# A causal mask moved from TensorE to VectorE in a two-layer transformer kernel

## The chip, the cores and the metric

The kernel runs on the 8 cores of one Trainium2 chip. Each core takes 2 of the 16 sequences and works alone; no core waits for another. The metric is the device time in microseconds of the slowest core. Each core has TensorE (PE, matrix multiplies, with PEld for its weight loads), VectorE (DVE), ScalarE (ACT), GpSimd (POOL) and SyncE (SP, which issues DMAs). The engines run their own queues in order and meet only at semaphores. SBUF is the working memory and PSUM, in 8 banks, takes what TensorE writes.

## What is computed

Two transformer layers over 16 sequences of 512 tokens and 128 features. The change lies in the attention of the first layer: 16 heads with queries and keys of width 64, and a causal mask.

```python
att = jnp.einsum('bhcq,bhCq->bhcC', q, k) / d_query
causal = jnp.arange(T)[:, None] >= jnp.arange(T)[None, :]
att = jnp.where(causal, att, -jnp.inf)
p = jax.nn.softmax(att, axis=-1)
y = jnp.einsum('bhcC,bhCv->bhcv', p, v)
z = jnp.einsum('dvh,bhcv->bcd', W, y) * (math.sqrt(d_embed / d_value) / num_heads)
x = x + z + ffn(xn)          # xn = layernorm(x); ffn: gated, 384 wide
```

The second layer has rotary attention against positional keys and a mixture of 8 experts. It is computed by other code, which the change does not touch.

## The kernel before

**Units.** The first layer's attention runs in 16 units: 2 sequences times 8 pairs of heads. A unit has two halves, j = 0 and 1, one for each head of its pair. The halves are numbered g = 2u + j, from 0 to 31.

**What a half does.** `scores` (lines 719 to 741, TensorE) multiplies queries by keys into PSUM. Queries are tiled in four blocks of 128 rows, and block i needs only the keys 0 to 128(i+1), so the four score blocks are 128, 256, 384 and 512 columns wide. In each block all columns but the last 128 are allowed by the mask; the last 128 columns are a triangle. After the products (two 16-bit matmuls, three in unit 0) a further matmul of `identb` with the 128x128 tile `causal` adds -1e30 above that triangle's diagonal (line 739). `maxima` (line 924, VectorE) takes the negated row maximum of each block into `neg_max`. `exponentials` (line 843, ScalarE) writes exp(score - maximum) into `prob` and its row sum into `total` through `accum_out`. `normalise` (lines 930 and 934, VectorE) inverts the four sums and scales the four blocks. `turn` (line 755, TensorE) transposes the blocks into PSUM, `copy_turned` (line 854, ScalarE) copies them out.

**What a unit does with both halves.** `weigh_values` (line 767, TensorE) multiplies by the values into the bank `mix_bank`; `y_high` (line 862, ScalarE) and `y_low` (line 939, VectorE) split the result into two 16-bit halves; `project_out` (line 780, TensorE) multiplies by W, and `add` (line 947, VectorE) adds it to x. `project_values` (line 715, TensorE) makes the values of a unit in the same `mix_bank`, so it waits until `y_low` of the unit before has read that bank.

**Order.** Each engine's order is written out by hand. For unit u it is

- TensorE: scores(u,0), project_out(u-2), turn(u-1,1), query and key projection (line 701), scores(u,1), weigh_values(u-1), turn(u,0), projection, project_values(u);
- VectorE: maxima(u,0), low half of the projection (line 915), add(u-2), normalise(u,0), maxima(u,1), low half of the projection, y_low(u-1), normalise(u,1);
- ScalarE: copy of the values (line 869), exponentials(u,0), copy_turned(u-1,1), high half of the projection (line 834), exponentials(u,1), y_high(u-1), copy_turned(u,0), high half of the projection.

The maxima and the exponentials go in three groups, `SHARE = ((3,), (2, 0), (1,))`: the semaphores `s_ready`, `max_done` and `exp_done` step once for block 3, once for blocks 2 and 0 together, once for block 1. The score banks are not doubled: scores of half g wait for the exponentials of half g - 1, group by group.

**Beside it.** Some units carry a piece of the first layer's feed-forward of the first sequence, of the normalisation or of the second layer's queries (class `Beside`), on TensorE, ScalarE and VectorE. GpSimd splits weights meanwhile, and from the first half of unit 13 on it prepares the second layer's queries (lines 1843 to 1876).

**Constants.** At the start GpSimd fills `ident` and `causal`, cuts the triangle, and casts `ident` to two more types (`constants`, lines 454 to 466). TensorE starts with 56 matmuls on `identb` as a warm-up (line 168), then turns the first normalised tokens (line 586).

Of the kernel before, what the change touches and what calls it, by code (L numbers as in the profile page):

```python
# [98 lines left out]
def build(nc, dram, out):  # L99
    c = Core()  # L100
    c.dram, c.out = dram, out
    with ExitStack() as ctx:
        def sb(name, shape, dt=F32):
# [4 lines left out]
        c.ident = sb("ident", [P, P])  # L108
        c.ident16 = sb("ident16", [P, P], F16)
        c.identb = sb("identb", [P, P], BF16)  # L110
        c.causal = sb("causal", [P, P], BF16)
        c.bo = sb("bo", [P, D])
        c.rot = sb("rot", [P, 2, NB, DH])
        c.keys = sb("keys", [P, GH, 2, SEQ], F16)
# [17 lines left out]

        c.act_gate = [sb(f"act_gate{k}", [P, SEQ]) for k in range(NHID)]
        c.product = [sb(f"product{k}", [P, SEQ]) for k in range(NHID)]
        c.hidden = [[[sb(f"hidden{j}_{k}_{n}", [P, SEQ], F16) for n in ("hi", "lo")] for k in range(NHID)]
                    for j in range(2)]

        c.q, c.rotated, c.crossed = (sb(n, [P, NB, H, DH]) for n in ("q", "rotated", "crossed"))
        c.packed_max = sb("packed_max", [P, NG, NB, GH, STRIP], F16)
# [187 lines left out]
class Weights:  # L327
# [126 lines left out]
    def constants(self, pool):  # L454

        c, ready = self.c, self.ident_ready
        pool.memset(c.ident[:, :], 0.0).then_inc(ready, 1)
        pool.memset(c.causal[:, :], 0.0).then_inc(ready, 1)
        pool.wait_ge(ready, 2)
        pool.affine_select(out=c.ident[:, :], in_=c.ident[:, :], compare_op=ALU.not_equal, fill=1.0,  # L460
                           base=0, pattern=[[-1, P]], channel_multiplier=1).then_inc(ready, 1)
        pool.affine_select(out=c.causal[:, :], in_=c.causal[:, :], compare_op=ALU.is_ge, fill=MASKED,
                           base=0, pattern=[[-1, P]], channel_multiplier=1).then_inc(ready, 1)
        pool.wait_ge(ready, 4)
        pool.tensor_copy(c.identb[:, :], c.ident[:, :]).then_inc(ready, 1)
        pool.tensor_copy(c.ident16[:, :], c.ident[:, :]).then_inc(ready, 1)
# [149 lines left out]
class Attention0:  # L616
# [100 lines left out]
        mm.then_inc(self.val_ready, 1)  # L717

    def scores(self, pe, unit, j):
        c, u = self.c, unit.number  # L720
        g = 2 * u + j
        if g == 0:
            pe.wait_ge(c.weights.ident_ready, 5)
        if u == 0:
            pe.wait_ge(self.first_lo, 2 * j + 2)
            (q_hi, q_lo), (k_hi, k_lo) = (self.first_halves(2 * j + n) for n in range(2))
            products = [(q_hi, k_hi), (q_hi, k_lo), (q_lo, k_hi)]
        else:

            pe.wait_ge(self.moved[j], 16 * self.MOVES * u)  # L730
            products = [(self.query[j], self.key[j][:, n]) for n in range(2)]
        for k, blocks in enumerate(self.SHARE):

            wait(pe, self.exp_done, 3 * (g - 1) + k + 1)
            for i in blocks:
                for n, (query, key) in enumerate(products):
                    pe.matmul(self.place[i], query[:, i * P:(i + 1) * P], key[:, 0:(i + 1) * P],  # L737
                              start=n == 0, stop=False)
                mm = pe.matmul(self.place[i][:, i * P:(i + 1) * P], c.identb[:, :], c.causal[:, :],  # L739
                               start=False, stop=True)  # L740
            mm.then_inc(self.s_ready, 1)

    def turn(self, pe, unit, j, k):
# [93 lines left out]
    def exponentials(self, act, unit, j, k):  # L837
# [3 lines left out]
        act.wait_ge(self.max_done, 3 * g + k + 1)  # L841
        for i in self.SHARE[k]:
            op = act.activation(self.prob[j][i][:, :], self.place[i], ACT.Exp, bias=self.neg_max[j][:, i:i + 1],  # L843
                                accum_out=self.total[j][:, i:i + 1])
        op.then_inc(self.exp_done, 1)

    def copy_turned(self, act, unit, j, k):
# [70 lines left out]

    def maxima(self, dve, unit, j):
        g = 2 * unit.number + j  # L920
        for k, blocks in enumerate(self.SHARE):
            dve.wait_ge(self.s_ready, 3 * g + k + 1)
            for i in blocks:
                op = dve.tensor_reduce(self.neg_max[j][:, i:i + 1], self.place[i], AX_X, ALU.max, negate=True)  # L924
            op.then_inc(self.max_done, 1)

    def normalise(self, dve, unit, j):
# [1016 lines left out]
```

## Time and profile before

The median of three runs is 402.80 us (402.79 to 402.82). The profiled execution took 402.25 us; its span on the slowest core, from the first to the last instruction, is 400.1 us, and the other 2.15 us lie around it.

| Engine | busy us | share of the span | instructions |
|---|---|---|---|
| PE | 367.7 | 92% | 2978 |
| DVE | 302.9 | 76% | 735 |
| ACT | 278.5 | 70% | 637 |
| POOL | 144.3 | 36% | 185 |

The first layer's attention takes the stretch from about 19 to 200 us. Busy shares are unions of instruction times. Neighbours on one engine overlap in the record (a matmul's fill, an operation's way out), so the distance from one start to the next is what an operation really costs its engine. Shares over the whole span mix stages; for a wait one has to look at the order of starts in one unit.

### The profile page before, as it was taken

What the parts mean: (1) busy time and instruction counts of PE and PEld (TensorE: products, weight loads), DVE (VectorE), ACT (ScalarE), POOL (GpSimd) and SP (SyncE); (2) the same over time, 40 slices, a digit from 0 to 9 for tenths busy, and PEclk for the clock granted to TensorE, in tenths of its full rate; (3) what the DMA queues carried; (4) which work ended last, traced back from release to release, by engine and by line L of the source; (5) the groups of instructions that cost most, each with busy time, mean ns of one, the idle gap of its engine ahead of it and who ended that gap; (6) DMA issues with size and microseconds to landing.
All of it is one profiled execution on the core that took longest, in us unless ns stands there. A gap on an engine that the chain in (4) does not pass through costs nothing.

```text
span 400.1 us, 8452 instructions; the slowest of 8 cores (398.1 to 400.1 us)
## 1 busy us (share of the span) xinstructions
PE 367.7 (92%) x2978; PEld 214.3 (54%) x2978; DVE 302.9 (76%) x735; ACT 278.5 (70%) x637; POOL 144.3 (36%) x185
## 2 busy tenths in 40 slices
PE   5889999999999999967988798899999989999995
PEld 5546676667777667646634333233333325666663
DVE  3488888888887988896589988998787614666665
ACT  1259898999887888837846666667767685655562
POOL 1413451155333373680082257110000004465651
PEclk9699999999999999996999999999999999999999
DMA  4615555565444443311000000000000000000000
GB/s 101 221 42 120 131 134 128 130 131 121 97 108 89 93 94 80 79 41 39 3 0 2 0 2 0 2 0 2 0 2 0 2 0 2 2 0 29 2 2 26
DMA packets 15209, 20.57 MB, mean 51 GB/s; under 512 B 2752, under 2 KB 9152, under 8 KB 15168
## 3 DMA queue, kind: packets, MB, share of 16 engines
q1 hardware_dynamic: 15024, 19.78, 21.2%
q8 instruction: 24, 0.39, 0.4%
q10 hardware_dynamic: 144, 0.26, 0.3%
q14 instruction: 17, 0.14, 0.1%
HBM read 7.71 MB, written 0.52 MB: 21 GB/s over the span
## 4 chain that ended last, share of the span: by engine, by line
PE 68%; DVE 22%; ACT 5%; issue 3%; DMA 1%; DVEq 0%; ACTq 0%
PE psum L1019 11%; PE psum L755 7%; DVE at_neg_max L1760 7%; PE psum L737 7%; PE psum L767 6%; PE psum L1572 6%; PE psum L1546 5%; PE psum L1030 5%; DVE at_prob L934 4%; PE psum L1559 4%; PE psum L701 4%; DVE at_neg_max L924 3%; PE psum L715 3%; ACT at_prob L843 3%; PE psum L780 2%
## 5 line engine op out<-in xcount | busy, mean ns | idle before, releaser
L1760 DVE TENSOR_REDUCE at_neg_max<-psum 128x1 f32<-128x512 f32 x128 | 83.5, 685 | 15.7 <-PE psum L1546 15.6
L843 ACT ACTIVATE at_prob<-psum,at_neg_max 128x512 f32<-128x512 f32 (+3 forms) x128 | 65.7, 526 | 25.4 <-DVE at_neg_max L924 25.3
L1711 ACT ACTIVATE at_probT<-psum 128x1024 f32<-128x1024 f32 x64 | 62.6, 1022 | 28.4 <-PE psum L1559 28.1
L924 DVE TENSOR_REDUCE at_neg_max<-psum 128x1 f32<-128x512 f32 (+3 forms) x128 | 53.9, 482 | 6.9 <-PE psum L739 6.7
L1546 PE MATMUL psum<-keys,qT 128*128 128x512 f16 x128 | 46.8, 384 | 8.4 <-DVE at_neg_max L1760 7.3
L1086 POOL TENSOR_TENSOR hidden_lo<-product,hidden_hi 128x512 f16<-128x512 f32 x33 | 37.6, 1157 | 39.5 <-ACT hidden_hi L1075 39.2
L934 DVE TENSOR_SCALAR at_prob<-at_prob,at_inv_total 128x128 f32<-128x128 f32 (+3 forms) x128 | 47.4, 433 | 1.1
L737 PE MATMUL psum<-at_key,at_query 128*128 128x128 f16 (+7 forms) x256 | 47.3, 305 | 0.2 <-DVE at_key L910 0.2
L854 ACT ACTIVATE at_probT<-psum 128x512 f32<-128x512 f32 (+3 forms) x128 | 45.8, 463 | 0.2
L755 PE MATMUL psum<-ident,at_prob 128*128 128x128 f32 x320 | 41.5, 276 | 3.3 <-DVE at_prob L934 3.2
L1559 PE MATMUL psum<-at_qmT,keys 128*128 128x512 f16 x128 | 37.8, 380 | 2.1 <-ACT at_qmT L1678 1.1
L767 PE MATMUL psum<-at_probT,at_val 128*64 128x512 f32 (+3 forms) x256 | 38.0, 439 | 0.2
L755 PEld LDWEIGHTS psum<-ident,at_prob 128*128 128x128 f32 x320 | 34.4, 141 | 6.7 <-DVE at_prob L934 4.0
L1546 PEld LDWEIGHTS psum<-keys,qT 128*128 128x128 f16 x128 | 11.5, 96 | 48.7 <-DVE at_neg_max L1760 43.9
L1093 DVE TENSOR_TENSOR product<-act_gate,psum 128x512 f32<-128x512 f32 x35 | 24.0, 686 | 13.4 <-PE psum L1019 8.5
L1572 PE MATMUL psum<-at_probT,val 128*32 128x512 f32 x256 | 33.5, 603 | 0.0
L1056 ACT ACTIVATE act_gate<-psum 128x512 f32<-128x512 f32 x32 | 19.1, 596 | 18.8 <-PE psum L1019 18.7
L767 PEld LDWEIGHTS psum<-at_probT,at_val 128*64 128x64 f32 x256 | 17.0, 136 | 21.0 <-issue 16.9
L739 PE MATMUL psum<-causal,identb 128*128 128x128 bf16 x128 | 27.0, 223 | 0.0
L737 PEld LDWEIGHTS psum<-at_key,at_query 128*128 128x128 f16 (+1 forms) x256 | 20.5, 99 | 11.3 <-issue 1.5
L843 ACT ACTIVATION_READ_ACCUMULATOR at_prob<-psum,at_neg_max 128x1 f32 x128 | 26.0, 203 | 0.0
L1115 DVE SCALAR_TENSOR_TENSOR x<-psum,dense_w,x 128x128 f32<-128x128 f32 x64 | 18.0, 344 | 8.5 <-PE psum L1030 8.4
(240 smaller groups left out, 796.3 us busy)
## 6 DMA issues: line engine op xcount, KB each, us to landing
at_key<-at_halves SPq DMA_DIRECT2D x60, 128.0 KB, 2.4
at_query<-at_halves SPq DMA_DIRECT2D x60, 64.0 KB, 2.0
loaded_moe<-in_moe SPq DMA_DIRECT2D x4, 512.0 KB, 4.4
loaded_moe_down<-in_moe_down SPq DMA_DIRECT2D x2, 512.0 KB, 5.8
keys<-in_keys SPq DMA_DIRECT2D x4, 256.0 KB, 3.9
loaded_qk<-in_qk SPq DMA_DIRECT2D x3, 256.0 KB, 7.8
x<-in_L_attn_x SPq DMA_DIRECT2D x2, 256.0 KB, 6.0
loaded_v<-in_v SPq DMA_DIRECT2D x1, 512.0 KB, 5.8
```

The lines of the kernel that those rows point to most:

```text
L737: pe.matmul(self.place[i], query[:, i * P:(i + 1) * P], key[:, 0:(i + 1) * P], start=n == 0, stop=False)
L755: mm = pe.transpose(bank[:, at + (i - kb) * P:at + (i - kb + 1) * P], self.prob[j][i][:, kb * P:(kb + 1) * P], self.c.ident[:, :])
L767: mm = pe.matmul(self.mix_bank[j * DQ:(j + 1) * DQ, kb * P:SEQ], self.val[:, kb, j * DQ:(j + 1) * DQ], self.probT[j][kb][:, :], start=kb = ...
L843: op = act.activation(self.prob[j][i][:, :], self.place[i], ACT.Exp, bias=self.neg_max[j][:, i:i + 1], accum_out=self.total[j][:, i:i + 1])
L854: op = act.activation(self.probT[j][kb][:, :], bank[:, at:at + SEQ - kb * P], ACT.Copy)
L924: op = dve.tensor_reduce(self.neg_max[j][:, i:i + 1], self.place[i], AX_X, ALU.max, negate=True)
L934: op = dve.tensor_scalar(prob, prob, self.inv_total[j][:, i:i + 1], None, ALU.mult)
L1546: pe.matmul(self.max_bank[n % 2], self.qT[:, g, t * P:(t + 1) * P], self.c.keys[:, s, 0, :], start=True, stop=True).then_inc(self.max_scor ...
L1559: mm = pe.matmul(self.s_bank[half][:, n * SEQ:(n + 1) * SEQ], self.c.keys[:, s, 1, key * P:(key + 1) * P], self.qmT[group % 2][:, :], star ...
L1572: mm = pe.matmul(self.y_bank[s * STRIP:(s + 1) * STRIP, :], self.val[:, key, g * GH + s, :], self.probT[group % 2][:, s, key, :], start=ke ...
L1711: act.activation(self.probT[group % 2][:, s, 2 * half:2 * half + 2, :].rearrange("p k t -> p (k t)"), self.s_bank[half], ACT.Exp, scale=RO ...
L1760: dve.tensor_reduce(self.neg_max[group % 2][:, t, s:s + 1], self.max_bank[n % 2], AX_X, ALU.max, negate=True).then_inc(self.max_done, 1)
```

## The change

The mask matmul goes. The tile `causal` becomes 512 columns wide: zeros, and in its last 128 columns the triangle of -1e30. VectorE's maximum becomes one call that reads a score block from PSUM and the last 128(i+1) columns of `causal` from SBUF, writes -(score + mask) back into the score block in place, and reduces it by minimum (starting from 1e30) into `neg_max` through an `accum_out`. The value in `neg_max` is the same as before. ScalarE's exponential reads the negated scores with a scale of -1. The wait for the constants moves from TensorE to VectorE. To make room, one of two sets of `hidden` tiles loses a tile that no instruction used.

```diff
-        c.causal = sb("causal", [P, P], BF16)
+        c.causal = sb("causal", [P, SEQ], BF16)
...
-        c.hidden = [[[sb(f"hidden{j}_{k}_{n}", [P, SEQ], F16) for n in ("hi", "lo")] for k in range(NHID)]
-                    for j in range(2)]
+        c.hidden = [[[sb(f"hidden{j}_{k}_{n}", [P, SEQ], F16) for n in ("hi", "lo")] for k in range(n_hid)]
+                    for j, n_hid in enumerate((NHID, NFH))]
...
-        pool.affine_select(out=c.causal[:, :], in_=c.causal[:, :], compare_op=ALU.is_ge, fill=MASKED,
+        pool.affine_select(out=c.causal[:, SEQ - P:SEQ], in_=c.causal[:, SEQ - P:SEQ], compare_op=ALU.is_ge, fill=MASKED,
...
     def scores(self, pe, unit, j):
-        c, u = self.c, unit.number
+        u = unit.number
         g = 2 * u + j
-        if g == 0:
-            pe.wait_ge(c.weights.ident_ready, 5)
...
                 for n, (query, key) in enumerate(products):
-                    pe.matmul(self.place[i], query[:, i * P:(i + 1) * P], key[:, 0:(i + 1) * P],
-                              start=n == 0, stop=False)
-                mm = pe.matmul(self.place[i][:, i * P:(i + 1) * P], c.identb[:, :], c.causal[:, :],
-                               start=False, stop=True)
+                    mm = pe.matmul(self.place[i], query[:, i * P:(i + 1) * P], key[:, 0:(i + 1) * P],
+                                   start=n == 0, stop=n == len(products) - 1)
...
             op = act.activation(self.prob[j][i][:, :], self.place[i], ACT.Exp, bias=self.neg_max[j][:, i:i + 1],
-                                accum_out=self.total[j][:, i:i + 1])
+                                scale=-1.0, accum_out=self.total[j][:, i:i + 1])
...
     def maxima(self, dve, unit, j):
         g = 2 * unit.number + j
+        if g == 0:
+            dve.wait_ge(self.c.weights.ident_ready, 4)
         for k, blocks in enumerate(self.SHARE):
             dve.wait_ge(self.s_ready, 3 * g + k + 1)
             for i in blocks:
-                op = dve.tensor_reduce(self.neg_max[j][:, i:i + 1], self.place[i], AX_X, ALU.max, negate=True)
+                mask = self.c.causal[:, SEQ - (i + 1) * P:SEQ]
+                op = dve.tensor_tensor_reduce(out=self.place[i], in0=self.place[i], in1=mask, scale=-1.0, scalar=-MASKED,
+                                              op0=ALU.add, op1=ALU.min, accum_out=self.neg_max[j][:, i:i + 1])
             op.then_inc(self.max_done, 1)
```

## Rows read from the trace of the kernel before

**Rows 1.** Windows, one unit each: us, busy by engine (count), clock, DMA

```profile
104.83:114.77 9.94, 9.94 (x95) 6.92 (x92) 8.32 (x23) 8.84 (x29) 3.55 (x4) 1.00 0.44 100
...
sum 137.76, PE 136.82 PEld 94.71 DVE 117.83 ACT 121.94 POOL 57.88; mean PE 10.52 PEld 7.29 DVE 9.06 ACT 9.38 POOL 4.45
```

**Rows 2.** Chain that ended last, window 104.8 to 114.8 us: shares by line

```profile
by line: PE psum L755 23.4%; PE psum L767 23.1%; PE psum L737 21.7%; PE psum L701 12.9%; PE psum L715 8.1%; PE psum L780 6.7%; PE psum L739 4.5%
```

**Rows 3.** Timeline of PE around unit 8: start us, us, instruction

```profile
104.17 0.22 PE L715 MATMUL psum<-VT_hi,xT_hi 128*128 128x128 f16 x1
...
104.83 0.59 PE L737 MATMUL psum<-at_key,at_query 128*128 128x512 f16 x2
...
114.08 0.23 PE L715 MATMUL psum<-VT_hi,xT_hi 128*128 128x128 f16 x1
...
114.77 0.59 PE L737 MATMUL psum<-at_key,at_query 128*128 128x512 f16 x2
```

**Rows 4.** Timeline of DVE around unit 8: start us, us, instruction [idle before]

```profile
103.12 0.69 DVE L939 TENSOR_TENSOR at_yT_lo<-psum,at_yT_hi 128x512 f16<-128x512 f32 x1 [0.90 <-ACT at_yT_hi L862]
...
105.52 1.69 DVE L924 TENSOR_REDUCE at_neg_max<-psum 128x1 f32<-128x512 f32 x4 [0.29 <-PE psum L739]
...
107.72 0.68 DVE L947 SCALAR_TENSOR_TENSOR x<-psum,x 128x512 f32<-128x512 f32 x1
108.49 0.18 DVE L930 RECIPROCAL at_inv_total<-at_total 128x4 f32<-128x4 f32 x1
...
109.89 1.68 DVE L924 TENSOR_REDUCE at_neg_max<-psum 128x1 f32<-128x512 f32 x4
...
113.34 0.69 DVE L939 TENSOR_TENSOR at_yT_lo<-psum,at_yT_hi 128x512 f16<-128x512 f32 x1 [1.17 <-ACT at_yT_hi L862]
```

**Rows 5.** Timeline of ACT around unit 8: start us, us, instruction [idle before]

```profile
106.31 0.69 ACT L843 ACTIVATE at_prob<-psum,at_neg_max 128x512 f32<-128x512 f32 x1 [0.68 <-DVE at_neg_max L924]
106.90 0.19 ACT L843 ACTIVATION_READ_ACCUMULATOR at_prob<-psum,at_neg_max 128x1 f32 x1
106.99 0.57 ACT L843 ACTIVATE at_prob<-psum,at_neg_max 128x384 f32<-128x384 f32 x1
...
110.67 0.69 ACT L843 ACTIVATE at_prob<-psum,at_neg_max 128x512 f32<-128x512 f32 x1 [0.42 <-DVE at_neg_max L924]
...
112.70 0.61 ACT L862 ACTIVATE at_yT_hi<-psum 128x512 f16<-128x512 f32 x1
```

**Rows 6.** Waits from 30 to 197 us: total us, times, longest

```profile
PEld psum L715 <- DVE at_yT_lo L939: 7.6, 11, 3.0
```

**Rows 7.** Groups by form, DVE, 40 to 230 us: busy us, mean ns | idle

```profile
L924 DVE TENSOR_REDUCE at_neg_max<-psum 128x1 f32<-128x512 f32 x28 | 19.2, 686 | 6.1 <-PE psum L739 5.9
...
L1251 DVE TENSOR_TENSOR product<-act_gate,psum 128x512 f32<-128x512 f32 x3 | 2.0, 677 | 0.0
```

**Rows 8.** Timeline of DVE at the start: two small operations in a row

```profile
7.32 0.17 DVE L534 TENSOR_TENSOR norm_means<-norm_stats 128x4 f32<-128x4 f32 x1
7.40 0.16 DVE L535 TENSOR_TENSOR norm_t<-norm_stats 128x4 f32<-128x4 f32 x1
```

**Rows 9.** Groups by form, ACT, 40 to 230 us: busy us, mean ns | idle

```profile
L843 ACT ACTIVATE at_prob<-psum,at_neg_max 128x384 f32<-128x384 f32 x28 | 16.0, 573 | 0.4 <-DVE at_neg_max L924 0.4
...
L1231 ACT ACTIVATE act_gate<-psum 128x512 f32<-128x512 f32 x3 | 1.8, 592 | 0.0
```

**Rows 10.** Chain of waits in the first 40 us: start us, us, what

```profile
20.17 0.16 PE psum L739
```

**Rows 11.** Timeline of PE at the start: first turn of the tokens

```profile
11.57 1.12 PE L586 MATMUL psum<-ident,norm_normed 128*128 128x128 f32 x4 [3.56 <-DVE norm_normed L579]
```

**Rows 12.** Timeline of POOL, 163 to 196 us: first and last of its work

```profile
163.66 1.80 POOL L1843 MEMSET packed<- 128x2048 f16 x1 [3.55 <-DVE at_prob L934]
...
175.19 3.98 POOL L1876 TENSOR_TENSOR packed_max<-packed,zero 128x1536 f16<-128x1536 f16 x2
```

**Rows 13.** Timeline of DVE, 163 to 196 us: normalisation of unit 14's first half

```profile
174.61 4.84 DVE L934 TENSOR_SCALAR at_prob<-at_prob,at_inv_total 128x128 f32<-128x128 f32 x4
```

## The prediction

> **What bounds the kernel now.** The windows come first, one for each of units 1 to 13: TensorE's record covers 136.82 of their 137.76 us [rows 1], and in the chain of waits through unit 8 every piece is TensorE's [rows 2]. That reads like a kernel bound by TensorE, in which each removed matmul is a gain. A covered record says only that TensorE was never idle longer than a matmul's fill, so I looked next at the three timelines of one plain unit, and at what each start follows.
>
> Unit 8 goes from scores to scores in 114.77 - 104.83 = 9.94 us [rows 3]. Through it runs a ring of dependencies:
>
> - scores of half 0 start at 104.83, VectorE's maxima at 105.52 (after idling on the mask matmul): 0.69 [rows 3, 4];
> - ScalarE's exponentials start at 106.31, 0.79 later, after idling 0.68 on VectorE [rows 5];
> - VectorE's reciprocal starts at 108.49, 2.18 later, when the fourth exponential is out; maxima of half 1 at 109.89, after the normalisation: 1.40 [rows 4];
> - exponentials of half 1 at 110.67, 0.78 later, again after idling on VectorE; then y_high at 112.70, with no idle time ahead of it: 2.03 [rows 5];
> - y_low at 113.34, 0.64 later [rows 4]; project_values at 114.08, 0.74 later; the next scores at 114.77: 0.69 [rows 3].
>
> The sum is 9.94, the whole unit, and no step has slack worth naming. So the unit is held by a ring over three engines, and TensorE happens to be nearly full as well. How general is that? The weight loads of project_values wait for y_low 11 times [rows 6]; of the 15 units that have a y_low ahead of them, 4 don't wait. The row before one of these four shows their slack: y_low ends at 103.12 + 0.69 = 103.81, project_values starts at 104.17 [rows 3, 4], so, less the 0.05 that the handover takes in unit 8 (114.03 to 114.08), 0.31 us. These are units held by TensorE.
>
> **What goes: 128 mask matmuls.** Line 739 has 4.5% of the 10.0 us of chain in unit 8, over 8 instances: 0.056 us each, 0.45 us a unit [rows 2]. In the ring only one of them counts, the one behind block 3 of half 0, since in half 1 VectorE comes later than the scores: -0.055 a unit. The other seven shorten TensorE's queue, and that is worth something only where TensorE holds the unit. In unit 0 the four masks of half 0 take 0.16 us each, and they stand on the chain [rows 10]: -0.64 once.
>
> **What comes: a dearer maximum.** The old reduction of 512 columns takes 686 ns, and the nearest operation with two inputs, one of them in PSUM, 677 ns [rows 7]. I take the main pass as no dearer. No row shows VectorE writing 512 columns into PSUM, or an accum_out on VectorE. ScalarE's exponential has one: a second row of 0.19 us follows each, and the next exponential starts 0.09 us after that row [rows 5]. VectorE's smallest operations start 0.08 us apart (7.32, 7.40) and last 0.17 [rows 8]. So the extra cost e of one maximum lies between 0 (result written with the operation) and 0.17 (a small operation that nothing overlaps); I take 0.08, which both the start distances of VectorE and of ScalarE's second row give. The Trainium skill speaks against the change here: "VectorE: DVE Perf Modes", in "Two Vector instructions with no wait between them", says that a Vector operation that also writes out its accumulator is two instructions, the main one and an accumulator read. It names no price there; with it e = 0 would be excluded, and without it the kernel would gain. No VectorE row here shows it yet.
>
> **Where e falls.** The exponential of block 3 starts after one maximum: +e. The second one needs three maxima (blocks 3, 2 and 0); today VectorE hands them over just in time: ScalarE idles 0.4 us in 28 instances ahead of that exponential [rows 9]. So it comes 3e later. The last needs four maxima but has two exponentials of cover. Half 0 thus ends 3e later, half 1 another 3e: 6e = 0.48 a unit. Queued behind the maxima on VectorE, the low half of the projection and add end at 107.72 + 0.68 = 108.40, 0.09 before the reciprocal [rows 4]; they move by 4e = 0.32, so by 0.23 past it, which the 0.24 from ScalarE covers. Above e = 0.09 this queue is the later one. In half 1 VectorE idles 1.17 us ahead of y_low [rows 4], which hides the same 4e.
>
> A unit held by the ring so changes by 6 x 0.08 - 0.055 = +0.425 us. A unit held by TensorE spends its slack first: 0.425 - 0.31 = +0.115.
>
> **The rest.** The wider memset: GpSimd's row of 2048 columns takes 1.80 us [rows 12], so 384 more columns cost an estimated 0.34 us (nothing to 0.7) ahead of the warm-up; behind the warm-up TensorE idles 3.56 us [rows 11], which hides it; without that cover it would be the 0.34. The moved wait asks for constants that are long there: nothing. The scale of -1 sits in the same instruction: a scaled copy of 512 columns takes 592 ns [rows 9], an unscaled one 0.61 us [rows 5], so nothing in either direction (0.02 an exponential at most). The dropped hidden tile has no instruction.
>
> One stretch absorbs its delay. GpSimd starts at 163.66 on a release from VectorE and works until 175.19 + 3.98 = 179.17; the normalisation of unit 14's half 0, stretched to 4.84 us, ends at 179.45, right behind it [rows 12, 13]. Both ends of that stretch move together, so one of the 15 rounds of the ring adds nothing.
>
> **Sum.** 15 rounds from unit 0 to unit 15; one absorbed, 4 with slack, 10 held by the ring: 10 x 0.425 + 4 x 0.115 - 0.64 = +4.07 us. The profiled execution took 402.25; 406.3 on its scale. The median of the runs is 0.55 above it: **406.9 us**. In terms of e the sum is 84e - 2.65 us, so the change breaks even at e = 0.032.
>
> **Rivals.**
>
> - *The accumulator is free* (the other side). The reduction's result leaves with the main pass, e = 0. Then the mask matmuls decide: -0.055 in ten rounds, -0.365 in four (TensorE's 0.45 less would allow more, the ring doesn't), -0.64 at the start: -2.65, 400.2 us. For it: the old reduction also writes one column per row and costs no second row. Against it: ScalarE's second row. It decides below e = 0.03.
> - *TensorE holds the layer*, as the chain says: 16 x 0.45 = -7.1, 395.7 us. It needs 0.45 us of slack in every round, and 11 of 15 have none to show.
> - *The accumulator read waits for the main pass to leave*: e = 0.17, a small operation in full. Then VectorE's queue is the later path in half 0 (4e - 0.09 = 0.59 against 0.51): 84 x 0.17 - 2.65 + 14 x 0.08 = +12.7, 415.5 us.
> - *Writing PSUM halves the pace*: the maxima take as long again, 2 x 1.68 = 3.36 a unit, and VectorE, 8.32 busy of 9.94 [rows 1], becomes the bound at some 12.3: +33, about 436 us. Only the missing row speaks for it.
>
> **How the numbers follow.** Forecast (e from 0.05 to 0.12, 404 to 410 us) 0.58; read that waits 0.16; half pace 0.03; free accumulator 0.12; TensorE alone 0.04; between (e from 0.022 to 0.041, within 0.8 us) 0.07. Half pace and the upper end of the waiting read (together 0.09) lie above 414, the two gains below 402 hold about 0.1 after their upper edge: range 401.8 to 414.0. A difference under 0.2% (0.8 us) can't be told from none here. Faster 0.16, same 0.07, slower 0.77.
>
> **What the profile after would show.** Right: no line 739; 128 short rows of VectorE beside the maxima, each followed 0.08 later by the next start; plain units of some 10.35 us; TensorE idle ahead of project_values, released by y_low, in all units but a few, and its record no longer covering the windows; 0.16 us of idle time ahead of ScalarE's second exponential; the stretch from GpSimd's start to its end unchanged. Wrong: plain units below 9.9 us, or maxima of one row each; or a second exponential that doesn't wait, which would leave 5e - 0.09 = 0.31 of the 0.48 us (VectorE's queue in half 0, one maximum in half 1).

## The result, and the profile after

The changed kernel takes 404.57 us (median; 404.36 to 404.74) against 402.79 for the kernel before, measured side by side: ratio 1.0047, 95% interval 1.0032 to 1.0062. It is slower by 1.8 us. The forecast was slower by 4.1 us, 406.9. The direction is right and the time lies in the range, but less than half of the forecast loss came. (Some executions here run with half of the cores at a lower clock and take several per cent longer; the medians and ratios below are of the others.)

The page of the changed kernel (its profiled execution took 404.37 us): the slowest core's span, then busy time, share of the span and instructions by engine.

```profile
span 402.6 us, 8324 instructions; the slowest of 8 cores (399.5 to 402.6 us)
...
PE 364.9 (91%) x2850; PEld 206.9 (51%) x2850; DVE 308.6 (77%) x863; ACT 281.1 (70%) x637; POOL 144.6 (36%) x185
```

TensorE has 128 instructions less, VectorE 128 more: each maximum is now two. In its groups by form (line, operation, shapes, count; busy us, mean ns; idle before), 40 to 230 us, the main pass and the read of its accumulator are separate:

```profile
L923 DVE CUSTOM_DVE_ANT_0 psum<-psum,causal 128x512 f32<-128x512 f32 x28 | 19.4, 694 | 4.8 <-PE psum L735 4.8
L923 DVE CUSTOM_DVE_ANT_0 psum<-psum,causal 128x384 f32<-128x384 f32 x28 | 16.7, 596 | 0.1
L923 DVE DVE_READ_ACCUMULATOR2_ANT at_neg_max<- 128x1 f32 x112 | 15.7, 140 | 0.0
```

The main pass of 512 columns takes 694 ns, the old reduction 686 [rows 7]. The read takes 140 ns. What that costs in time, VectorE's timeline of unit 8 shows, half 0 (start us, us, instruction):

```profile
106.78 0.70 DVE L923 CUSTOM_DVE_ANT_0 psum<-psum,causal 128x512 f32<-128x512 f32 x1
107.39 0.14 DVE L923 DVE_READ_ACCUMULATOR2_ANT at_neg_max<- 128x1 f32 x1
107.39 0.60 DVE L923 CUSTOM_DVE_ANT_0 psum<-psum,causal 128x384 f32<-128x384 f32 x1
107.91 0.14 DVE L923 DVE_READ_ACCUMULATOR2_ANT at_neg_max<- 128x1 f32 x1
107.91 0.33 DVE L923 CUSTOM_DVE_ANT_0 psum<-psum,causal 128x128 f32<-128x128 f32 x1
...
108.54 0.69 DVE L911 SCALAR_TENSOR_TENSOR at_halves<-psum,at_halves 128x512 f16<-128x512 f32 x1
```

A read's row starts in the same instant as that of the next pass; the two lie side by side. The four maxima take 108.54 - 106.78 = 1.76 us from the first start to what follows; the old four took 1.60, reckoned the same way. ScalarE's timeline of the same unit gives the exponentials, the first two of half 0 and the first of half 1:

```profile
107.63 0.69 ACT L839 ACTIVATE at_prob<-psum,at_neg_max 128x512 f32<-128x512 f32 x1 [0.69 <-DVE at_neg_max L923]
108.22 0.19 ACT L839 ACTIVATION_READ_ACCUMULATOR at_prob<-psum,at_neg_max 128x1 f32 x1
108.39 0.58 ACT L839 ACTIVATE at_prob<-psum,at_neg_max 128x384 f32<-128x384 f32 x1
...
112.15 0.69 ACT L839 ACTIVATE at_prob<-psum,at_neg_max 128x512 f32<-128x512 f32 x1 [0.48 <-DVE at_neg_max L923]
```

TensorE's timeline has this unit's scores, project_values and the next unit's scores:

```profile
106.14 1.25 PE L735 MATMUL psum<-at_key,at_query 128*128 128x512 f16 x8
...
115.66 0.23 PE L715 MATMUL psum<-VT_hi,xT_hi 128*128 128x128 f16 x1 [0.16 <-DVE at_yT_lo L939]
...
116.33 1.25 PE L735 MATMUL psum<-at_key,at_query 128*128 128x512 f16 x8
```

| term, unit 8, half 0 | before [rows 3 to 5] | after | change |
|---|---|---|---|
| scores to maxima | 0.69 | 106.78 - 106.14 = 0.64 | -0.05 |
| maxima to first exponential | 0.79 | 107.63 - 106.78 = 0.85 | +0.06 |
| first to second exponential | 0.68 | 108.39 - 107.63 = 0.76 | +0.08 |
| second exponential to reciprocal | 1.50 | 109.90 - 108.39 = 1.51 | +0.01 |
| the whole unit | 9.94 | 116.33 - 106.14 = 10.19 | +0.25 |

(The starts are rounded; by the ruler below such a round, from one unit to the next, costs 0.27.) Half 1 has the same three additions (from 111.30, 112.15 and its second exponential at 112.91), and no saving. TensorE now idles 0.16 us ahead of project_values, where it idled for nothing before.

Over longer stretches I use one ruler: the end of the normalisation of half 0 (line 934), from unit 1 to unit 13, twelve rounds of the ring. The window of that stretch on the slowest core of the changed kernel (us; busy by engine; clock; DMA):

```profile
36.02:165.98 129.96, 125.74 (x1060) 82.05 (x1060) 113.99 (x386) 114.46 (x346) 51.36 (x70) 1.00 0.47 107
```

The same window of the kernel before:

```profile
35.77:163.60 127.83, 127.35 (x1157) 88.61 (x1158) 109.46 (x290) 112.49 (x346) 51.43 (x70) 1.00 0.49 110
```

TensorE's record covered all but 0.5 us of it before; now 4.2 us are open. In the mean of the eight cores the twelve rounds went from 127.86 to 129.97, +2.10; the cores of each kernel agree within 0.1. The forecast for these twelve was 8 x 0.425 + 4 x 0.115 = 3.86. Round by round (slowest cores; 1 to 2 first, 12 to 13 last): +0.27, +0.27, +0.16, +0.27, +0.07, +0.15, -0.03, +0.27, +0.06, +0.36, +0.27, 0.00.

### The profile page after: what moved, and what is told of

It is laid out like the page before. It is cut to its first block, busy times and chain, and to the rows that moved or that the text cites. A ratio compares the mean times of both kernels' runs of the same rounds, so it can differ in the third digit from the quotient of the medians.

```text
span 402.6 us, 8324 instructions; the slowest of 8 cores (399.5 to 402.6 us)
## 1 busy us (share of the span) xinstructions
PE 364.9 (91%) x2850; PEld 206.9 (51%) x2850; DVE 308.6 (77%) x863; ACT 281.1 (70%) x637; POOL 144.6 (36%) x185
## 4 chain that ended last, share of the span: by engine, by line
PE 55%; DVE 29%; ACT 10%; issue 4%; DMA 1%; ACTq 0%; DVEq 0%
PE psum L1019 11%; DVE at_prob L934 7%; ACT at_prob L839 7%; DVE at_neg_max L1760 7%; PE psum L1572 6%; PE psum L1546 5%; PE psum L1030 5%; DVE psum L923 5%; PE psum L1559 4%; PE psum L735 4%; PE psum L763 3%; PE psum L751 3%; PE psum L701 2%; PE psum L715 2%; DVE at_yT_lo L939 2%
## 5 line engine op out<-in xcount | busy, mean ns | idle before, releaser
L923 DVE CUSTOM_DVE_ANT_0 psum<-psum,causal 128x512 f32<-128x512 f32 (+3 forms) x128 | 59.0, 521 | 6.7 <-PE psum L735 6.5
L735 PE MATMUL psum<-at_key,at_query 128*128 128x128 f16 (+7 forms) x256 | 43.0, 310 | 0.3 <-ACT at_prob L839 0.2
L1572 PE MATMUL psum<-at_probT,val 128*32 128x512 f32 x256 | 33.5, 603 | 0.0
L735 PEld LDWEIGHTS psum<-at_key,at_query 128*128 128x128 f16 (+1 forms) x256 | 22.5, 101 | 18.3 <-issue 2.2
L1019 PE MATMUL psum<-xT_hi,moe_hi 128*128 128x512 f16 x64 | 24.3, 379 | 0.0
```

The costliest lines, as they stand in the source:

```text
L735: mm = pe.matmul(self.place[i], query[:, i * P:(i + 1) * P], key[:, 0:(i + 1) * P], start=n == 0, stop=n == len(products) - 1)
L923: op = dve.tensor_tensor_reduce(out=self.place[i], in0=self.place[i], in1=mask, scale=-1.0, scalar=-MASKED, op0=ALU.add, op1=ALU.min, accu ...
L1019: mm = pe.matmul(bank, self.weights[w][:, e, m, k * P:(k + 1) * P], x[a], start=n == 0, stop=n == 2)
L1572: mm = pe.matmul(self.y_bank[s * STRIP:(s + 1) * STRIP, :], self.val[:, key, g * GH + s, :], self.probT[group % 2][:, s, key, :], start=ke ...
```

## The experiments

Each kernel ran beside the kernel before, on the same chip; runs of different times are compared by their ratios to it. "Twelve rounds" is the ruler above, mean of eight cores: 127.86 before, 129.97 changed.

**The matmuls go, nothing comes.** In the kernel before (cut; the products' last matmul now closes each block):

```diff
-                mm = pe.matmul(self.place[i][:, i * P:(i + 1) * P], c.identb[:, :], c.causal[:, :],
-                               start=False, stop=True)
...
```

> The kernel before without its 128 mask matmuls; the old reduction stays, so the attention is not causal. Measure: the 12 rounds from the end of the normalisation in unit 1 (half 0) to that in unit 13, 127.86 us before and 129.97 after on the mean of the cores. Theory A (a ring over three engines holds most units; only the mask behind block 3 of half 0 lies in it): a round in the ring loses 0.055 us, a round that TensorE holds loses its slack of 0.31 on top, so 8 x 0.055 + 4 x 0.365 = 1.9 us less, 126.0; time 400 us. Theory B (TensorE holds the layer): 0.45 us in each of the 12 rounds, 5.4 us less, 122.5; time 396 us.

Measured 402.01 us, ratio 0.9983 (0.9971 to 0.9994); twelve rounds 127.27, -0.6. TensorE lost some 5 us of matmuls in that stretch and 0.6 came back. Five of the ring's eight rounds gained 0.05 to 0.06 each, as forecast. The round from unit 3 gained nothing: the maxima of unit 4 start right behind VectorE's normalisation, so no mask matmul lies in the path there. The rounds from units 10 and 11 changed by -0.11 and +0.17: GpSimd normalises tokens and splits weights there, and with the shifted times unit 11's normalisation on VectorE took 1.27 us instead of 1.33 in half 0, and 1.57 instead of 1.28 in half 1, where its rows overlap GpSimd's. The four "TensorE-held" rounds gained 0.38 together, about 0.10 each and not 0.365. The waits of TensorE's weight loads, 60 to 130 us (line, waited for: total us, times, longest), have a line there that the kernel before lacks:

```profile
PEld psum L1188 <- ACT at_probT L852: 1.0, 3, 0.3
```

The feed-forward piece (L1188 here, L1190 in the other two) waits for ScalarE's copies of the transposes. So these four units, too, hang on a ring: exponentials of half 0, the copies behind them, the feed-forward piece in the same bank, weigh_values and TensorE's queue behind it, up to the next scores. In the kernel before, TensorE and this ring were nearly tied: in unit 6 the copies end at 88.02 and the feed-forward piece starts at 88.13, right behind the scores. Theory B falls.

**Both masks.** The changed kernel, with the mask matmuls kept (cut):

```diff
+                mm = pe.matmul(self.place[i][:, i * P:(i + 1) * P], c.identb[:, :], c.causal[:, SEQ - P:SEQ],
+                               start=False, stop=True)
...
```

> The changed kernel with the 128 mask matmuls put back as well (the mask is added twice), so only the price of VectorE's new operation stands against the kernel before. Theory A (the price is latency in the ring: 0.065 us at the first maximum and 0.155 at the first three, in each half): 0.31 us in each round that the ring holds, nothing in the four that have 0.31 us of slack: 8 x 0.31 = 2.5 us over the 127.86 of before, 130.3; unit 8 at 10.25. Theory C (what costs is VectorE's total time, 0.15 us a half, 0.30 a unit, in every unit): 12 x 0.30 = 3.6 us, 131.5, the four TensorE-held units growing too.

Measured 406.9 us (two executions at 408.3, two at 405.5), ratio 1.0104 (1.0065 to 1.0143); twelve rounds 130.57. The two halves of the change add up: 130.57 + 127.27 - 127.86 = 129.98, the changed kernel's 129.97. VectorE's part alone is +2.71, TensorE's -0.6. That they agree to 0.01 is partly luck: the -0.6 contains the 0.17 beside GpSimd, which the changed kernel doesn't have. Theory A came near (130.3), but not by its own account: the eight ring rounds took 2.2 of the 2.71, two of them only 0.16 and 0.08, and the four others, where it had nothing, took 0.11 to 0.14 each. Theory C, 0.30 in every round, falls.

**The mask without the accumulator.** In the changed kernel (cut; with no maximum computed, the exponential subtracts 0 and its scale is +1 again):

```diff
-                op = dve.tensor_tensor_reduce(out=self.place[i], in0=self.place[i], in1=mask, scale=-1.0, scalar=-MASKED,
-                                              op0=ALU.add, op1=ALU.min, accum_out=self.neg_max[j][:, i:i + 1])
+                op = dve.tensor_tensor(self.place[i], self.place[i], mask, ALU.add)
...
```

> The changed kernel with a plain two-input add of the mask into PSUM in place of the reducing operation: no accumulator, no maximum; the exponential takes a constant 0 for the maximum and a scale of +1. Theory A (the accumulator read is the price: 0.14 us of latency behind each pass, and it takes the first three maxima 0.155 us longer): distances from one pass's start to the next fall back to those of the old reduction (0.60, 0.47, 0.20, 0.33 us), the first exponential starts 0.79 us after the first pass instead of 0.85, the second 0.68 after the first; the 12 rounds take what they take without the mask, about 126.0. Theory D (the pass that writes 128 to 512 columns into PSUM is itself slower): distances stay 0.61, 0.52, 0.25, 0.38 and the second exponential still comes 0.10 us late or more; 12 rounds near 128.5.

Measured 402.62 us, ratio 0.9987 (0.9974 to 1.0); twelve rounds 127.39, against 127.27 with no mask at all. (126.0 was missed for the reason just found: both theories had the four units wrong.) Groups by form, VectorE, 40 to 230 us:

```profile
L923 DVE TENSOR_TENSOR psum<-psum,causal 128x512 f32<-128x512 f32 x28 | 19.4, 694 | 5.3 <-PE psum L735 5.2
L923 DVE TENSOR_TENSOR psum<-psum,causal 128x384 f32<-128x384 f32 x28 | 15.5, 555 | 0.2 <-PE psum L735 0.2
```

VectorE's timeline of one half in this kernel:

```profile
106.11 1.69 DVE L923 TENSOR_TENSOR psum<-psum,causal 128x512 f32<-128x512 f32 x4
107.72 0.68 DVE L911 SCALAR_TENSOR_TENSOR at_halves<-psum,at_halves 128x512 f16<-128x512 f32 x1
```

Four additions with two inputs, written back to PSUM, take 1.61 us, as the four old reductions did; with the accumulator 1.76. So the second input and the write cost nothing, and the price comes with the accumulator: 0.01 us behind the first pass, 0.05 behind each of the others, and 0.06 more until the first exponential starts. This run takes out the minimum together with the read. That it is the read rests on the rows: the first pass, which starts beside no read, lasts 694 ns in both kernels; the pass of 384 columns, which starts beside one, lasts 596 ns with it and 555 without.

**Fewer maxima ahead of the second exponential.** The changed kernel, blocks in groups of one, one and two; block 0 moves to the bank of block 1 (cut):

```diff
-    SHARE = ((3,), (2, 0), (1,))
+    SHARE = ((3,), (2,), (1, 0))
...
```

> The changed kernel with the blocks regrouped: groups (3), (2), (1, 0) in place of (3), (2, 0), (1), block 0 moved to block 1's bank. The second exponential then waits for two maxima, not three. Theory A (the handover of the second exponential holds the ring): it starts 0.68 us after the first instead of 0.76, 0.08 less in each half; in half 0 the reciprocal can gain at most what VectorE's queue ahead of it allows (add ends 0.08 before it), so 0.13 to 0.17 us a round in the ring, 8 rounds: 1.0 to 1.4 us less than the 129.97 of the changed kernel, 128.6 to 129.0. Theory C (VectorE's total time): the work is the same, 129.97 stays.

The twelve rounds come out at 128.81 as theory A said. ScalarE's timeline of unit 8:

```profile
107.98 0.70 ACT L839 ACTIVATE at_prob<-psum,at_neg_max 128x512 f32<-128x512 f32 x1 [0.73 <-DVE at_neg_max L923]
...
108.66 0.57 ACT L839 ACTIVATE at_prob<-psum,at_neg_max 128x384 f32<-128x384 f32 x1
```

The second exponential follows in 0.68 us again. But the time is 404.73, ratio 1.0045 (1.0028 to 1.0062): nothing of the 1.2 us reached it. On four cores, the slowest among them, the stretch behind unit 15 took 209.7 us where it takes 208.4 in the changed kernel; there the granted clock was half for a stretch at about 226 to 232 us. Windows of 225 to 234 us on the slowest cores, of this kernel and of the changed one:

```profile
225.00:234.00 9.00, 7.44 (x31) 2.37 (x30) 7.48 (x23) 5.15 (x7) 5.04 (x16) 0.81 0.00 0
225.00:234.00 9.00, 7.21 (x42) 2.58 (x39) 8.70 (x29) 5.19 (x8) 4.42 (x15) 1.00 0.00 0
```

That fits the other executions too: in five of the seven of this kernel the slowest core's mean clock was 0.970, in the five of the changed kernel 0.974 to 0.979.

**The same regrouping in the kernel before.**

```diff
-    SHARE = ((3,), (2, 0), (1,))
+    SHARE = ((3,), (2,), (1, 0))
...
```

> The kernel before with the regrouping alone: groups (3), (2), (1, 0). Theory A (the second exponential waits only where three maxima come later than the first exponential ends; with the old reduction they come just in time, 0.4 us of idle time in 28 instances): at most 0.015 us a half, so the 12 rounds stay at 127.86 within 0.3. Rival E (regrouping is worth 0.08 us a half whatever the operation, for instance by the other bank of block 0): 127.86 - 1.15 = 126.7.

402.45 us, ratio 0.9998 (0.9989 to 1.0007), twelve rounds 127.92. The regrouping is worth something only where the accumulator makes the maxima late.

**The old way for the widest block.** Regrouped, and block 3 of units 1 to 15 masked by matmul and reduced as before:

```diff
+    def by_matmul(u, i):
+        return u > 0 and i == 3
...
+                if self.by_matmul(unit.number, i):
+                    op = dve.tensor_reduce(self.neg_max[j][:, i:i + 1], self.place[i], AX_X, ALU.max, negate=True)
+                    continue
...
```

> The changed kernel, regrouped, with block 3 of units 1 to 15 masked and reduced the old way (mask matmul, TENSOR_REDUCE); blocks 2, 1 and 0, and all of unit 0, keep the new operation. Theory A (only the first exponential and the handover of the second lie in the ring; both are then as before): 12 rounds near the 127.86 of before, 127.6 to 128.2 (VectorE's queue ahead of the reciprocal gets 0.13 longer against 0.09 of slack); the end of the normalisation in unit 0 keeps its 0.83 us gain over before; time 402.0 to 402.8. Theory C (VectorE's total time holds the layer): three of four extra costs stay, 12 x 0.22 us over before, 130.5.

402.88 us, ratio 1.0008 (0.999 to 1.0025); twelve rounds 128.14, as theory A said. The three terms of the ring are back at their old values, and by the ratios (1.0008 against 1.0047) the time falls some 1.6 us below the changed kernel's: here the 1.8 us of the rounds do reach the time. But the start keeps its gain as well (scores to the end of the first normalisation 6.76 us; 7.62 before), and against the kernel before the time, forecast at 402.0 to 402.8, shows none of that 0.86. In the profiled execution, one of the two longest, all eight cores show the half clock in unit 1, six of them for 6.8 us, and two again at 226 to 232 us.

**Loosening the second ring.** The changed kernel, with the transposes of the feed-forward's bank made and copied first, and the feed-forward piece waiting for that copy alone:

```diff
-    TURNS = (((0, 0),), ((1, 0), (3, 3 * P)), ((2, 0),))
+    TURNS = (((2, 0),), ((0, 0),), ((1, 0), (3, 3 * P)))
...
-            pe.wait_ge(c.attention0.pT_copied, 6 * u + 3 * window)
+            pe.wait_ge(c.attention0.pT_copied, 6 * u + 3 * window - 2)
...
```

> The changed kernel with the three groups of transposes in another order: the one in PSUM bank 7, which the feed-forward pieces of units 5, 6, 7 and 9 need, is copied out first instead of last, and those pieces wait for that copy alone. TensorE's work is the same. Theory A (a second ring holds these rounds: exponentials of half 0, ScalarE's copies of the transposes, the feed-forward piece, weigh_values, y_high): the piece starts up to 0.3 us earlier in each of the four rounds, until the first ring or TensorE holds them: units 5, 6 and 9 shrink from 11.12, 11.26 and 11.97 us by 0.2 to 0.4 each, the 12 rounds from 129.97 to 128.6 to 129.3. Rival (TensorE's own work holds these rounds, as the forecast had it): no change, 129.97.

407.12 us, ratio 1.0117 (1.0097 to 1.0137); twelve rounds 130.65: neither theory. y_high did come 0.13 earlier in units 5 and 6 and 0.21 in unit 9, reckoned from the scores, so the copies held it. But the transposes into that bank now stand first and wait for the feed-forward's previous result to be read out; waits of TensorE's matmuls, 60 to 130 us:

```profile
PE psum L751 <- DVE product L1251: 1.0, 3, 0.3
```

project_values starts 0.29 us later behind y_low in units 5, 6 and 7. In units 3 and 12, where that bank holds turned tokens, the transposes wait the same way (0.6 us, for line 596), and it starts 0.50 later. The order before had hidden this.

**Both of the last two,** the widest block the old way and the other order of the transposes (cut):

```diff
+        return u > 0 and i == 3
...
+    TURNS = (((2, 0),), ((0, 0),), ((1, 0), (3, 3 * P)))
```

> The mixed kernel (block 3 of units 1 to 15 masked the old way, the rest the new way, blocks regrouped) together with bank 7 copied out first. If the first ring is back at its old length and the second ring is gone, the four rounds with feed-forward pieces keep TensorE's relief of up to 0.3 us each: 12 rounds 126.6 to 127.3 against 127.86 of before, and the 0.83 us at the start: 401.0 to 402.0 us. If the rivals hold in either part, 402.5 to 404.

405.15 us, ratio 1.0059 (1.0045 to 1.0073), twelve rounds 128.83: the same new wait. Missed, for the reason above.

**The new maximum in unit 0 alone.** Units 1 to 15 masked by matmul and reduced as before (cut):

```diff
+                if unit.number > 0:
+                    op = dve.tensor_reduce(self.neg_max[j][:, i:i + 1], self.place[i], AX_X, ALU.max, negate=True)
+                    continue
...
```

> The new maximum only in unit 0, where it takes 0.83 us off the start; units 1 to 15 masked and reduced the old way. Both theories: scores to the end of the first normalisation in unit 0 6.8 us (before 7.62), the 12 rounds from unit 1 to unit 13 as before, 127.9. Theory A (the start's gain stays): the stretch from that end to the same end in unit 1 stays between 8.8 and 9.7 us, and the time is 0.8 below the kernel before, 402.0 us. Theory L (the gain is given back to TensorE's clock): most cores show a granted clock of one half for 6.8 us in unit 1, as in the changed kernel and in the mixed one, the stretch takes 10.3 to 10.9 us there, and the time is 402.6 to 403.2.

402.77 us, ratio 1.0011 (1.0001 to 1.0022): theory L, though its low clock is shorter than forecast on most cores. The start took 6.76 us, twelve rounds 127.88, and unit 0 to unit 1 took 9.6 to 11.1 us over the cores (8.8 to 10.4 before). All eight cores show the half clock there, three for 6.8 us and five for 3.4; in the kernel before seven show it, for 3.4 us, and the slowest doesn't. Window of that stretch on the slowest core (the third figure from the end is the granted clock):

```profile
25.73:36.86 11.13, 9.95 (x62) 7.01 (x62) 8.44 (x32) 8.41 (x27) 3.55 (x4) 0.69 0.40 88
```

A mean of 0.69 over 11.13 us is (1 - 0.69) x 11.13 / 0.5 = 6.9 us at the lower level, 1.2 GHz. TensorE's timeline of the changed kernel, whose slowest core has the same stretch at half clock, shows what came before it there:

```profile
25.14 1.31 PE L751 MATMUL psum<-ident,at_prob 128*128 128x128 f32 x10 [1.53 <-DVE at_prob L934]
27.59 0.59 PE L701 MATMUL psum<-xT_hi,QK_hi 128*128 128x512 f16 x1 [1.13 <-DVE at_halves L911]
```

It idled 1.53 and 1.13 us; the granted clock is 1.00 up to 26.7 us, within the second of these idle times, and 0.50 from 26.8 to 33.5. The projection's matmul then takes 0.59 us, later in the same timeline 0.38. In the kernel before the idle times there were 0.83 and 0.97: the mask matmuls had filled the rest. Idle time of this size doesn't settle it alone: one core of the changed kernel kept the full clock.

**The same with TensorE kept busy.** The kernel just shown with 36 matmuls without use, into banks that stand free there:

```diff
+        if g == 0:
+            for _ in range((22, 0, 14)[k]):
+                pe.matmul(bank[:, 0:P], self.c.identb[:, :], self.c.identb[:, :], start=True, stop=True)
```

> The kernel with the new maximum in unit 0 alone, and 22 more matmuls without use ahead of unit 0's first transposes, where TensorE idles 1.53 us in the changed kernel, and 14 ahead of that unit's last transposes of half 0. If the idle time is what brings the low clock of unit 1 (theory L): no half clock between 24 and 35 us on most cores, unit 0 to unit 1 in some 8.8 us, time 401.6 to 402.1 us. If the low clock comes from something else: as without these matmuls, or up to 0.8 us later.

401.40 us, ratio 0.9973 (0.9961 to 0.9986): faster than the kernel before, the only version here that is so by more than the 0.2%. TensorE's timeline on the slowest core:

```profile
24.83 1.40 PE L749 MATMUL psum<-identb 128*128 128x128 bf16 x22
26.43 1.09 PE L759 MATMUL psum<-ident,at_prob 128*128 128x128 f32 x8 [0.20 <-DVE at_prob L945]
27.35 0.94 PE L749 MATMUL psum<-identb 128*128 128x128 bf16 x14
```

The window from unit 0 to unit 1 there:

```profile
26.37:35.33 8.96, 8.10 (x78) 6.02 (x79) 8.35 (x31) 8.19 (x27) 3.56 (x4) 1.00 0.43 93
```

The granted clock is 1.00, and the stretch takes 8.95 to 8.97 us on all eight cores. In the twelve executions the slowest core's mean clock was 0.982 or 0.983, in the twelve without these matmuls 0.974 to 0.979.

**The same matmuls in the changed kernel.**

```diff
+            for _ in range((22, 0, 14)[k]):
+                pe.matmul(bank[:, 0:P], self.c.identb[:, :], self.c.identb[:, :], start=True, stop=True)
```

> The changed kernel with the same 36 matmuls without use in unit 0. Theory L: unit 0 to unit 1 falls from 10.9 us on six cores to some 9.1 on all, and the time from 404.57 to 402.8 to 403.6 us: about half of the measured loss would be the clock's and not the rounds'. Otherwise 404.4 to 405.

403.99 us, ratio 1.0038 (1.0023 to 1.0053). Unit 0 to unit 1 is 9.07 us on all eight cores, as theory L said; but the time, expected 1.0 to 1.8 lower, gave back 0.6 by the medians and 0.4 by the ratios, less than the intervals can tell apart. On its slowest core the half clock appeared later instead, at about 229 to 232 us, and the stretch behind unit 15 took 209.8.

**And in the kernel before,** 10 and 14 of them:

```diff
+            for _ in range((10, 0, 14)[k]):
+                pe.matmul(bank[:, 0:P], self.c.identb[:, :], self.c.identb[:, :], start=True, stop=True)
```

> The kernel before with 10 matmuls without use ahead of unit 0's first transposes (TensorE idles 0.83 us there) and 14 ahead of the last ones of half 0. Theory L: unit 0 to unit 1, 8.8 to 10.4 us over the cores before, falls to some 8.8 on all; the slowest core of the profiled execution had no half clock there, so the time falls little, to 402.0 to 402.8 us. Otherwise no change, 402.6 to 403.0.

402.05 us, ratio 0.9989 (0.9979 to 0.9998); unit 0 to unit 1 8.8 us on all eight cores. In the three kernels with these matmuls none of 24 cores shows the half clock between 20 and 35 us; in the one with the new maximum in unit 0 alone and without them, all eight do. Between these three, the start's worth can be read without the low clock of unit 1: 402.05 - 401.40 = 0.65, and the change's as a whole: 403.99 - 402.05 = +1.94, with the late half clock of the changed kernel's slowest core in it.

## Why the prediction was right in direction and too large

**Right: the ring.** Plain units are held by the ring over three engines, not by TensorE, though its record was full. Without the mask matmuls five of the ring's eight rounds gained 0.05 to 0.06, the 0.055 of the forecast, and the five microseconds of TensorE's time that they took were worth 0.6. The rival "TensorE holds the layer" (395.7; its 16 x 0.45 is 7.2 and not 7.1) falls.

**Right: a price of the accumulator.** The free accumulator (400.2), the read that waits in full (415.5) and the half pace (436) all fall. The sentence of the Trainium skill, in "VectorE: DVE Perf Modes", "Two Vector instructions with no wait between them", that such an operation is two instructions, agrees with the trace: VectorE has 128 instructions more, and the 112 reads in the stretch above take 140 ns each.

**Wrong, first term: the size of e.** This is the step that failed first: the mechanism came, at two thirds of its price. "I take 0.08", six times a unit, 0.48. I had reasoned that a small operation pushes its successor by the distance between two starts. The read's row starts together with the next pass and delays it by 0.01 to 0.05. What is measured per half: +0.065 to the first exponential, +0.085 more to the second, +0.01 to the reciprocal, together 0.16, so 0.32 a unit where 0.48 stood. (The steps are from the starts with one more digit, equal in all plain units.) A round of the ring costs 0.32 - 0.055 = +0.265 and not 0.425. Over the eight ring rounds of the ruler that is 8 x 0.16 = 1.28 of the 1.74 by which the forecast for the twelve was too high (3.86 against 2.12 on the slowest cores).

**Wrong, second term: which rounds.** "10 held by the ring, 4 by TensorE with 0.31 of slack."

- Two of the ring rounds are shielded, 0.16 and 0.00 instead of 0.265 (from units 3 and 12). In both units ScalarE copies the next normalised tokens just ahead of the exponentials of half 1, and that copy ends later than the maxima. ScalarE's timeline of the changed kernel, unit 3:

```profile
57.23 0.60 ACT L591 ACTIVATE xT_hi<-psum 128x512 f16<-128x512 f32 x1 [0.26 <-PE psum L586]
57.73 0.68 ACT L839 ACTIVATE at_prob<-psum,at_neg_max 128x512 f32<-128x512 f32 x1
```

  No idle time stands ahead of the exponential: the delay of that half, 0.16, is swallowed. In the round from 3 to 4 the mask matmul isn't in the path either, as said, so nothing is gained there: 0.265 - 0.16 + 0.055 = 0.16. In unit 13 the second exponential of half 0 isn't late, so the round from 12 to 13 adds nothing. Together 0.37.

- The four others are held by the second ring through ScalarE's copies. In it half 1's exponentials don't count, only half 0's: -0.055 + 0.16, less 0.03 to 0.04 of slack in TensorE's order. They added 0.07, 0.15, -0.03 and 0.06, together 0.25 where 4 x 0.115 = 0.46 stood (unit 7's normalisation of half 0 took 1.36 us instead of 1.28, which moves 0.08 from the third of them to the second). My 0.31 of slack was half the truth: y_low left that much room, but the room was not TensorE's to give. In the changed kernel the feed-forward piece starts behind the copies (waits of TensorE's weight loads, 60 to 130 us):

```profile
PEld psum L1190 <- ACT at_probT L850: 1.0, 3, 0.3
```

  The room ahead of project_values is still there, in unit 6 94.22 - (93.16 + 0.69) = 0.37 less the handover of 0.05 (timelines of VectorE and TensorE):

```profile
93.16 0.69 DVE L939 TENSOR_TENSOR at_yT_lo<-psum,at_yT_hi 128x512 f16<-128x512 f32 x1 [0.69 <-ACT at_yT_hi L858]
94.22 0.22 PE L715 MATMUL psum<-VT_hi,xT_hi 128*128 128x128 f16 x1
```

- Against these, 0.09 in unit 11 is a normalisation that ran longer while GpSimd worked too (1.42 us, 1.33 before). The parts make 1.28 + 0.37 + 0.21 - 0.09 = 1.77; the difference was 1.74.

**The start.** Forecast -0.64; scores to the end of the first normalisation went from 7.62 to 6.79, -0.83, on every core. The four masks were worth more than 0.16 each: from the first scores of unit 0 to the projection behind them TensorE took 21.95 - 19.36 = 2.59 us, and now 20.03 - 18.30 = 1.73. But what they leave behind is idle time, and in the changed kernel's profiled execution six cores paid for it with a half clock of 6.8 us in unit 1 (unit 0 to unit 1 10.9 us, 9.07 with the holes filled). The prediction had no such rival.

**Wrong, third term: one more round.** After unit 13 the forecast had one round absorbed and one held by the ring, 0.425. The first did add nothing (15.85 us in both kernels; the stretched normalisation ends right behind GpSimd again). The second, from unit 14 to 15, didn't grow either: 12.29 us on the slowest core, 12.33 before. Both kernels have 6.8 us of half clock in it, so what it costs at full clock is not shown, nor why it didn't grow.

**Sum without the clock of unit 1:**

| term | forecast | measured |
|---|---|---|
| start | -0.64 | -0.83 |
| unit 0 to 1 (measured with filler matmuls, 9.07 - 8.79) | +0.425 | +0.28 |
| unit 1 to 13 | +3.86 | +2.10 |
| unit 13 to 15 | +0.425 | -0.04 |
| behind unit 15 | 0 | +0.15 |
| sum | +4.07 | +1.66 |

The medians show +1.78, and +1.94 between the two kernels with filler. The remaining 0.1 to 0.3 is not assigned: where the half clock falls differs between cores and runs, and the metric is the slowest core. Why it appears at 226 to 232 us in some kernels I have not settled.

**The rest.** The wider memset took 0.52 us where it took 0.20, and TensorE still idles 3.19 us behind the warm-up, which hides it. The exponential of 512 columns takes 688 ns with its scale of -1, 687 before. The moved wait shows in no term. Of the expected signs in the profile three didn't come as described: the next start doesn't follow a read by 0.08, it coincides with it; plain units take 10.19 us, not 10.35; and the second exponential is 0.085 late, not 0.16.

## What to carry to other kernels

A full engine record and a chain that names one engine don't make it the bound: price a saving by the ring of starts, and for every unit that seems to be held otherwise, follow what its first late instruction waits for before giving it slack. An instruction that the trace doesn't show yet is best priced by where its row could start, not only by how long it is. And where a saving leaves TensorE idle, look at the granted clock behind the hole, and try it with the hole filled: the same gain at the start was worth nothing in one kernel and 0.65 us in the other.

## What the runs showed of the hardware

- A VectorE operation with two inputs, one in PSUM, that writes PSUM back, costs the distance of a plain reduction: 1.61 us for the four blocks, 1.60 for the old maxima.
- The accumulator read of VectorE is a row of 0.14 us that starts with the next pass. That pass starts 0.01 us later behind 512 columns and 0.05 behind narrower ones, and its row is 0.04 us longer (596 ns for 384 columns, 555 without a read). ScalarE's instruction that waits for the value starts 0.06 to 0.07 us later than behind a plain reduction.
- Around idle times of 1.53 and (at full clock) 1.13 us on TensorE, with 1.31 us of transposes between them, the granted clock fell to its lower level on seven of eight cores, for 6.8 us on six of them; with 0.83 and 0.97 it fell on seven of eight for 3.4 us. With the idle times filled it stayed at 1.00 on 24 of 24 cores.
- VectorE's normalisation of a half takes 1.27 us in most units. In the run without mask matmuls, where unit 11's overlaps GpSimd's weight split, it took 1.57; in unit 14, behind GpSimd's longest stretch of work, 4.84 [rows 12, 13].
